# A decoder of two layers: weight loads issued inside the norms' blocks, the tokens loaded beside the identity, and three weights of the later layers loaded early and kept

## The chip, the core and the metric

The kernel runs on one core of a Trainium2 chip. The metric is the device time of one execution in microseconds (us), as a median of several runs. The engines are called PE (TensorE, matmuls), PEld (its weight loads), DVE (VectorE), ACT (ScalarE), POOL (GpSimd) and SP (SyncE, which here only issues DMAs); each runs its own list of instructions and waits for others on semaphores.

## What is computed

Tokens `x` (2048 of width 256) pass two decoder layers of three branches each; after every branch the sum of branch and input is normalised (mean 0, variance 1 over the width). Cut to what matters:

```python
x = _layernorm(x + mamba(x))            # own norm with gamma, beta; W_in (256x1024), W_x, W_dt, scan over 2048 steps, W_out
x = _layernorm(x + attend(x, ctx))      # ctx: 1601 rows of 256; one head; W_out
x = _layernorm(x + experts_top2(x))     # router_W (256x8), 8 experts, two for each token, weighted
x = _layernorm(x + attn_of_one(x))      # 2048 sequences of length 1: softmax is 1, so x @ wv.T @ wo.T and biases
x = _layernorm(x + attend16(x, ctx))    # 16 heads, causal; w_q, w_k, w_v, w_o (256x256 each)
x = _layernorm(x + experts_choice(x))   # Wg (8x256): each expert takes its 256 best tokens; W1, W2, W3
```

(The mamba branch adds its input itself, so the code doubles `x` there.)

## The kernel before

The program is a chain of stages, one after the other: `make_identity`, `load_tokens`, `state_space` (the mamba branch), then norm, `attend_context`, norm, `route_to_two`, norm, `self_attention_of_one`, norm, `attend_heads`, norm, `experts_choose`, and a last norm that writes the output. The tokens stay in SBUF as `X` (128 partitions, 16 tiles of 256), and each norm also leaves them turned as `xT`, from which the next stage's matmuls read.

A stage consists of one or more blocks (`with nc.Block()`). In a block every engine has its own list; at the block's end all engines wait for each other, and only then does any of them start on the next block. So an instruction in a block starts after the last instruction of all engines of the block before, and a block that holds nothing but DMA issues keeps the four other engines idle for as long as SP takes to issue them. No planner sets the order: each list is in the order of the code.

Loads of weights stand in four kinds of places. `loads_ahead` (L2525) allocates tiles that are kept for a later stage, and issues their DMAs on SP in a block of its own (L2529 to L2533); it doesn't wait for them to land. It is called for `mamba_first` (`w_in`, `w_x`, `w_dt`), `mamba_second` (`w_gate`), `one` (four tensors of the attention of length 1) and `ctx` (`contextT` of 1.6 MB and `w_outT`). `state_space` issues seven small parameter tensors and `w_out` in another block of that kind (L227 to L233), and `load_tokens` the tokens in four pieces in a third (L2540 to L2544). Thus one such block stands in front of everything, three more in front of the mamba norm, and two (`one`, `ctx`) in front of the norm after the mamba branch, `first_norm`. The third kind is a load at the head of the block that uses it: `attend_heads` loads `wq` (L1649), and its first matmuls (L1685) wait for it at L1680; `experts_choose` loads `wg` (L2185), DVE waits for it at L2317 and spreads it into `wg_rep` (L2318), and the scores' matmuls (L2236) wait for that. The fourth is a load inside a running block: `w_o` (L1821) in the large block of `attend_heads`.

`normalise` (L71) is one block. DVE computes the statistics (only the mamba norm does so itself, L114, four tiles as each piece of the tokens lands; the others find them made), then a short chain between DVE and ACT gives the reciprocal root and the shift (L116 to L128), then DVE and ACT normalise the tiles, PE turns them (L184) and DVE and ACT bring them to `xT`. In the mamba norm DVE and ACT wait for the parameters (L131, L151) behind the shift. SP has nothing to do in a norm, but in the last one, where it stores the output.

The first block of `attend_heads` (L1646) makes the queries: eight units of four matmuls with `wq`, each split by ACT and DVE (L1696 to L1709) into three bf16 parts, which SP stores to DRAM (L1616) as they come and then loads back in another layout (L1621). SP's first issues there are `wq` and four pieces of the keys (L1626).

Of the kernel before, what the change touches and what calls it, by code (L numbers as in the profile page):

```python
# [18 lines left out]
P = 128  # L19
S = 2048  # L20
D = 256
DB = D // P
TILES = S // P
GT = 4
# [19 lines left out]
def make_identity(nc, keep):  # L44
# [15 lines left out]
    return ident, built, eps, stats  # L60
# [10 lines left out]
def normalise(nc, name, X, xT, constants, to=None, affine=None, affine_loaded=None, arrived=None, out=None):  # L71
# [11 lines left out]
    with ExitStack() as ctx:  # L83
# [23 lines left out]
        with nc.Block() as block:  # L107
# [56 lines left out]

            if out is not None:
# [22 lines left out]
def state_space(nc, X, xT, constants, w, x_arrived):  # L188
# [13 lines left out]
    with ExitStack() as outer:  # L202
# [24 lines left out]
        with nc.Block() as block:  # L227
            @block.sync
            def _(sp):
                for to, what in ((gamma, "gamma"), (beta, "beta"), (conv_w, "conv_w"), (conv_b, "conv_b"), (b_dt, "b_dt"),  # L230
                                 (skip, "D_skip"), (a_log, "A_log")):
                    sp.dma_start(to[:], w[what]).then_inc(params, 16)
                sp.dma_start(w_out[:], w["W_out"]).then_inc(wide_loaded, 16)  # L233

        with ExitStack() as ctx:
            def sb(n, shape, dt_=F32):
                return ctx.enter_context(nc.sbuf_tensor(f"mamba_{n}", shape, dt_))

            loads, w_arrived = loads_ahead(nc, ctx, "mamba_first", {"w_in": w["W_in"][:, :, 0:DI], "w_x": w["W_x"], "w_dt": w["W_dt"]})  # L240
            w_in, w_x, w_dt = loads["w_in"], loads["w_x"], loads["w_dt"]
            loads, gate_arrived = loads_ahead(nc, ctx, "mamba_second", {"w_gate": w["W_in"][:, :, DI:2 * DI]})
# [3 lines left out]
                      affine_loaded=(params, PARAMS * 16), arrived=x_arrived)  # L246
# [1321 lines left out]
def attend_heads(nc, X, xT, ident, heads, w_qT, w_oT, K):  # L1568
# [22 lines left out]
    with ExitStack() as outer:  # L1591
# [3 lines left out]
        w_o = keep("w_o", [P, DB, D])  # L1595
# [3 lines left out]
        w_o_loaded = outer.enter_context(nc.semaphore("heads_w_o_loaded"))  # L1599
# [30 lines left out]
        with ExitStack() as ctx:  # L1630
            def sb(n, shape, dt=F32):
# [4 lines left out]
            wq = sb("wq", [P, DB, D])  # L1636
            rest = [sb(f"rest{h}", [P, 512]) for h in range(4)]
            product = [ctx.enter_context(nc.psum_tensor(f"heads_product{h}", [P, 512], F32)) for h in range(4)]
            loaded, product_ready, part1, rest1, part2, part3, zeroed = (
                sem(n) for n in ("loaded", "product_ready", "part1", "rest1", "part2", "part3", "zeroed"))  # L1640
# [5 lines left out]
            with nc.Block() as block:  # L1646
                @block.sync
                def _(sp):
                    sp.dma_start(wq[:], w_qT).then_inc(loaded, 16)  # L1649
# [29 lines left out]
                def _(pe):  # L1679
                    pe.wait_ge(loaded, 16)  # L1680
# [351 lines left out]
        with ExitStack() as ctx:  # L2032
# [5 lines left out]
            with nc.Block() as block:  # L2038
# [28 lines left out]
                def _(dve):  # L2067
# [5 lines left out]
                    dve.wait_ge(stats_left, TILES)  # L2073

def experts_choose(nc, X, xT, ident, w, rows_back):

# [576 lines left out]
```

## Time and profile before

| what | value |
|---|---|
| device time, median of 3 runs | 1971.98 us (1970.54 to 1972.75) |
| the profiled execution's own time | 1967.69 us |
| its span in the trace | 1966.0 us |
| busy PE, DVE, ACT, POOL | 85%, 58%, 45%, 30% of the span |
| mean granted clock of PE | 0.928 of full speed |

The span is the time from the first to the last instruction in the trace; 1.7 us of the execution's time lie around it. The profiled execution was 4.3 us shorter than the median of the three timed runs. Shares of busy time are means over stages that follow each other, so they say little on any one of them; what a stage is worth is read from its own stretch of the timeline: which engine starts when, and what it waited for in front of that.

### The profile page before, as it was taken

How to read it: one execution, taken by the hardware profiler on the slowest of the kernel's cores; microseconds unless marked ns; L12 is line 12 of the kernel's file. 1: busy time of each engine (PE TensorE's matmuls, PEld its weight loads, DVE VectorE, ACT ScalarE, POOL GpSimd, SP SyncE). 2: the span in 40 equal slices, each digit the busy share in tenths (PEclk: the TensorE clock that was granted, in tenths of full speed). 3: DMA queues.
4: the chain of work that ended last, by engine and by line, in shares of the span. 5: the costliest groups of instructions: out<-in, count | busy, mean ns of one | idle time of the engine just before them, and what ended most of it. 6: DMA issues, size and time to landing. Idle time of an engine off the chain costs nothing. (4 is left out here: it accounts for less than half of the span.)

```text
span 1966.0 us, 30635 instructions
## 1 busy us (share of the span) xinstructions
PE 1673.3 (85%) x9903; PEld 1146.0 (58%) x9904; DVE 1132.5 (58%) x2032; ACT 893.1 (45%) x1666; POOL 597.5 (30%) x451
## 2 busy tenths in 40 slices
PE   5988999999867999779999956699997999983593
PEld 3347777777656999569999954233332333352583
DVE  5557787878653444531111134787886888777213
ACT  2467777777403333534443422146664565641111
POOL 0009999999901110013333311110000001000241
PEclk9889999999988999889999978789998999985797
DMA  2005656565514000256777831520202002004264
GB/s 79 3 11 110 122 115 123 112 124 112 119 43 189 0 0 0 78 186 204 230 210 223 230 87 31 200 59 3 59 2 60 2 3 59 2 2 150 64 181 122
DMA packets 92930, 182.11 MB, mean 93 GB/s; under 512 B 14770, under 2 KB 54028, under 8 KB 87292
## 3 DMA queue, kind: packets, MB, share of 16 engines
q1 hardware_dynamic: 67020, 136.76, 21.5%
q0 software_dynamic: 25792, 43.85, 12.6%
q8 instruction: 65, 1.06, 0.2%
q14 instruction: 53, 0.43, 0.1%
HBM read 120.13 MB, written 31.09 MB: 77 GB/s over the span
## 5 line engine op out<-in xcount | busy, mean ns | idle before, releaser
L1980 DVE TENSOR_REDUCE heads_partial<-heads_round 128x1 f32<-128x401 f32 (+11 forms) x715 | 368.8, 576 | 81.4 <-PE heads_round L1884 45.3
L590 POOL TENSOR_TENSOR mamba_read<-mamba_state,mamba_c_all 128x1024 f32<-128x1024 f32 x128 | 323.7, 2748 | 153.3 <-DVE mamba_state L570 151.9
L1964 ACT ACTIVATE heads_probs<-heads_scores 128x1024 f32<-128x1024 f32 (+4 forms) x296 | 259.5, 917 | 218.3 <-PE heads_scores L1912 218.1
L570 DVE TENSOR_TENSOR_SCAN mamba_state<-mamba_decay,mamba_a_log,mamba_ring 128x512 f32<-128x512 f32 x192 | 230.9, 1262 | 57.8 <-ACT mamba_decay L533 32.9
L1884 PE MATMUL heads_round<-heads_k,heads_q 96*128 96x401 bf16 (+11 forms) x715 | 229.1, 361 | 24.8 <-DMA heads_q<-heads_q 11.7
L533 ACT ACTIVATE mamba_decay<-mamba_dt,mamba_rate 128x512 f32<-128x512 f32 x256 | 184.4, 720 | 104.2 <-DVE mamba_state L570 99.9
L477 PEld LDWEIGHTS mamba_ring<-mamba_diag_b,mamba_x 128*128 128x128 f32 x1536 | 180.0, 192 | 26.2 <-issue 21.7
L1884 PEld LDWEIGHTS heads_round<-heads_k,heads_q 96*128 96x128 bf16 x715 | 63.5, 98 | 219.9 <-DVE heads_partial L1980 157.1
L477 PE MATMUL mamba_ring<-mamba_diag_b,mamba_x 128*128 128x128 f32 x1536 | 181.2, 275 | 2.2 <-issue 2.2
L1912 PE MATMUL heads_scores<-heads_q,heads_k 99*128 99x512 bf16 (+4 forms) x592 | 165.4, 362 | 4.8 <-issue 4.8
L1864 POOL TENSOR_SCALAR_AFFINE_SELECT heads_probs<-heads_probs 128x512 f32<-128x512 f32 (+1 forms) x52 | 33.0, 634 | 436.9 <-ACT heads_probs L1964 436.9
L489 PE MATMUL mamba_y_ps<-mamba_read,ident 128*128 128x512 f32 x288 | 138.0, 602 | 31.6 <-POOL mamba_read L590 31.6
L1466 DVE TENSOR_TENSOR route_plain<-route_answer_ps,route_b 128x256 f32<-128x256 f32 x39 | 16.6, 425 | 236.3 <-PE route_answer_ps L1382 236.3
L1371 PEld LDWEIGHTS route_hiddenT_ps<-route_rowsT,route_W 128*128 128x128 f32 x1248 | 147.9, 195 | 3.7 <-issue 1.5
L1371 PE MATMUL route_hiddenT_ps<-route_rowsT,route_W 128*128 128x128 f32 x1248 | 148.5, 278 | 1.3 <-ACT route_rowsT L1410 1.2
L1929 PE MATMUL heads_mixed_ps<-heads_probs,heads_quad_values 128*32 128x512 f32 (+4 forms) x1184 | 145.1, 562 | 1.2 <-POOL heads_probs L1864 1.2
L1382 PE MATMUL route_answer_ps<-route_W,route_hiddenT 128*128 x624 | 141.2, 380 | 1.0 <-DVE route_answer L1470 1.0
L1382 PEld LDWEIGHTS route_answer_ps<-route_W,route_hiddenT 128*128 128x128 f32 x624 | 115.7, 190 | 15.3 <-issue 1.4
L1322 POOL DMA_INDIRECT route_rows_out<-route_answer,route_give x39 | 63.8, 1636 | 137.5 <-DVE route_answer L1470 133.4
L1410 ACT ACTIVATE route_rowsT<-route_turned_ps,route_ln_b,route_ln_g 128x128 f32<-128x128 f32 x78 | 31.4, 453 | 162.2 <-PE route_turned_ps L1363 162.2
L509 ACT ACTIVATE mamba_diag_b<-ident,mamba_b_col 128x128 f32<-128x128 f32 x256 | 98.4, 386 | 1.1 <-PEq L41 1.1
L489 PEld LDWEIGHTS mamba_y_ps<-mamba_read,ident 128*128 128x128 f32 x288 | 49.2, 191 | 71.8 <-POOL mamba_read L590 37.3
(463 smaller groups left out, 2673.3 us busy)
## 6 DMA issues: line engine op xcount, KB each, us to landing
route_W<-in_L_ffn_W_dram SPq DMA_DIRECT2D x39, 1024.0 KB, 5.0
mamba_inner<-mamba_read POOLq DMA_DIRECT2D x56, 512.0 KB, 5.4
mamba_c_all<-mamba_spread SPq DMA_DIRECT2D x64, 256.0 KB, 3.3
heads_q<-heads_q SPq DMA_DIRECT2D x20, 384.0 KB, 5.4
heads_k<-heads_k SPq DMA_DIRECT2D x20, 300.2 KB, 8.3
route_b<-in_L_ffn_b_dram SPq DMA_DIRECT2D x39, 128.0 KB, 3.2
choice_W<-in_L_ffn_W1T_dram SPq DMA_DIRECT2D x8, 512.0 KB, 3.7
choice_W<-in_L_ffn_W3T_dram SPq DMA_DIRECT2D x8, 512.0 KB, 4.6
```

What stands on the lines that cost most here:

```text
L477: last = nc.tensor.matmul(to[:, tb * P:(tb + 1) * P], dtxT(c, tb)[:, m * P:(m + 1) * P], diag_b[k % DIAGS][:, tb, :], start=True, stop=True)
L489: last = nc.tensor.matmul(y_ps[:, m0 + e, :], ident[:], read[p % READS][:, e, :], start=(n == 0), stop=(n == NS - 1), skip_group_check=True)
L533: nc.scalar.activation(decay[u % DECAYS][:], dt[:, m, c * C:(c + 1) * C], ACT.Exp, scale=rate[:, m, n:n + 1]).then_inc(decay_ready, 1)
L570: nc.vector.tensor_tensor_scan(state[p % STATES][:, u % PAIR, :], decay[u % DECAYS][:], ring[:, slot_of_unit[u] % RING, :], carry[:, n, m: ...
L590: nc.gpsimd.tensor_tensor(read[p % READS][:], state[p % STATES][:], c_all[k % 2][:].unsqueeze(1).broadcast_to([P, PAIR, C]), ALU.mult).the ...
L1371: last = nc.tensor.matmul(hiddenT_ps[h][:, f, :], W1[h][:, b, f * P:(f + 1) * P], rowsT[h][:, b, :], start=(b == 0), stop=(b == DB - 1))
L1382: last = nc.tensor.matmul(answer_ps[:, 0:D], hiddenT[h][:, f, :], W2[:, bass.ds(e * FB + f, 1), :].rearrange("p a b -> p (a b)"), start=(f ...
L1884: last = nc.tensor.matmul(to[:, 0:size], queries[h][j][0:ROWS, t * P:(t + 1) * P], keys[h][j][0:ROWS, c0:c0 + size], start=True, stop=not ...
L1912: last = nc.tensor.matmul(scores[p][0:m, e, c:512], keys[h][j][:, k * P:k * P + m], queries[h][j][:, g * GS + c:(g + 1) * GS], start=True, ...
L1929: last = nc.tensor.matmul(mixed_ps[j * VW:(j + 1) * VW, c:512], quad_values[h][0:m, k, j, :], probs[u % 2][0:m, j, c:512], start=(k == 0), ...
L1964: nc.scalar.activation(probs[u % 2][0:m, 2 * p:2 * p + 2, c:512], scores[p][0:m, :, c:512], ACT.Exp, scale=SCALE).then_inc(probs_ready, 1)
L1980: V.reduce_max(partial[:, j * GT + t, c:c + 1], source[:, 0:size], AX_X).then_inc(piece_done, 1)
```

## The change

`loads_ahead` no longer issues: it returns the list of its DMAs. `normalise` takes such a list (`loads`), and SP issues it at the start of the norm's block, beside the norm's own work. `make_identity` issues the tokens on SP in the block in which POOL makes the identity; `load_tokens` and the block of the parameters are gone. So six blocks that held only DMA issues disappear: four at the start (tokens, parameters and `w_out`, `mamba_first`, `mamba_second`) and two ahead of `first_norm` (`one`, `ctx`). In the mamba norm SP issues the parameters, `w_in`, `w_x`, `w_dt`, `w_gate` and last `w_out`; in `first_norm` `contextT` and `w_outT` come first, then `one`, then a new group `late`: `wq`, `wo` and `wg`, which stay in SBUF until `attend_heads` and `experts_choose` use them. The loads of these three in their own stages are gone, and the waits for them are now waits for `late_arrived`.

```diff
-def make_identity(nc, keep):
+def make_identity(nc, keep, X, x):
...
+    arrived = [keep.enter_context(nc.semaphore(f"tokens_arrived{g}")) for g in range(GROUPS)]
     with nc.Block() as block:
+        @block.sync
+        def _(sp):
+            for g in range(GROUPS):
+                sp.dma_start(X[:, g * GT:(g + 1) * GT, :], x[:, g * GT:(g + 1) * GT, :]).then_inc(arrived[g], 16)
+
         @block.gpsimd
...
-def normalise(nc, name, X, xT, constants, to=None, affine=None, affine_loaded=None, arrived=None, out=None):
+def normalise(nc, name, X, xT, constants, to=None, affine=None, affine_loaded=None, arrived=None, out=None, loads=()):
...
+            if loads:
+                @block.sync
+                def _(sp):
+                    for where, what, landed in loads:
+                        sp.dma_start(where, what).then_inc(landed, 16)
...
-        with nc.Block() as block:
-            @block.sync
-            def _(sp):
-                for to, what in ((gamma, "gamma"), (beta, "beta"), (conv_w, "conv_w"), (conv_b, "conv_b"), (b_dt, "b_dt"),
-                                 (skip, "D_skip"), (a_log, "A_log")):
-                    sp.dma_start(to[:], w[what]).then_inc(params, 16)
-                sp.dma_start(w_out[:], w["W_out"]).then_inc(wide_loaded, 16)
...
             normalise(nc, "mamba_norm", X, xT, constants, to=normed, affine=(gamma, beta),
-                      affine_loaded=(params, PARAMS * 16), arrived=x_arrived)
+                      affine_loaded=(params, PARAMS * 16), arrived=x_arrived,
+                      loads=param_issues + first_issues + second_issues + [(w_out[:], w["W_out"], wide_loaded)])
...
-                    sp.dma_start(wq[:], w_qT).then_inc(loaded, 16)
                     load_keys(sp, 0, 0)
...
-                    pe.wait_ge(loaded, 16)
+                    pe.wait_ge(*w_arrived)
...
-                    sp.dma_start(w_o[:], w_oT).then_inc(w_o_loaded, 16)
...
-                    sp.dma_start(wg[:], w["WgT"]).then_inc(loaded, 16)
...
-                    dve.wait_ge(loaded, 16)
+                    dve.wait_ge(*wg_arrived)
...
     tensors = {n: keep.enter_context(nc.sbuf_tensor(f"{name}_{n}", list(what.shape), F32)) for n, what in loads.items()}
-    with nc.Block() as block:
-        @block.sync
-        def _(sp):
-            for n, what in loads.items():
-                sp.dma_start(tensors[n][:], what).then_inc(arrived, 16)
-    return tensors, (arrived, 16 * len(loads))
...
+    issues = [(tensors[n][:], what, arrived) for n, what in loads.items()]
+    return tensors, (arrived, 16 * len(loads)), issues
...
-        x_arrived = load_tokens(nc, keep, X, a["x"])
...
+        late, late_arrived, late_issues = loads_ahead(nc, keep, "late", {"wq": a["L1_xattn_w_qT"], "wo": a["L1_xattn_w_oT"], "wg": a["L1_ffn_WgT"]})
...
-            normalise(nc, "first_norm", X, xT, constants)
+            normalise(nc, "first_norm", X, xT, constants, loads=context_issues + one_issues + late_issues)
```

In the lists of SP below a branch stands at the start of a block and another at its end, so two branches in a row are a boundary between two blocks. At the start of the program SP's list, before (from the last of the seven parameters, `a_log`, on):

```order
L232 DMA mamba_a_log<-in_L_attn_A_log_dram 128x64
L233 DMA mamba_w_out<-in_L_attn_W_out_dram 128x1024
L227 UNCONDITIONAL_BRANCH
L2530 UNCONDITIONAL_BRANCH
L2533 DMA mamba_first_w_in<-in_L_attn_W_in_dram 128x2x512
L2533 DMA mamba_first_w_x<-in_L_attn_W_x_dram 128x192
L2533 DMA mamba_first_w_dt<-in_L_attn_W_dt_dram 16x512
L2529 UNCONDITIONAL_BRANCH
L2530 UNCONDITIONAL_BRANCH
L2533 DMA mamba_second_w_gate<-in_L_attn_W_in_dram 128x2x512
L2529 UNCONDITIONAL_BRANCH
```

and with the change, from the same parameter on:

```order
L175 DMA mamba_a_log<-in_L_attn_A_log_dram 128x64
L175 DMA mamba_first_w_in<-in_L_attn_W_in_dram 128x2x512
L175 DMA mamba_first_w_x<-in_L_attn_W_x_dram 128x192
L175 DMA mamba_first_w_dt<-in_L_attn_W_dt_dram 16x512
L175 DMA mamba_second_w_gate<-in_L_attn_W_in_dram 128x2x512
L175 DMA mamba_w_out<-in_L_attn_W_out_dram 128x1024
L113 UNCONDITIONAL_BRANCH
```

The parameters and weights are now issued in one block, the norm's own, in one run of twelve, with `w_out` last; before, the norm's block came after the last row of the first list.

SP's list ahead of and in `first_norm`, before (L694 begins `attend_context`):

```order
L2530 UNCONDITIONAL_BRANCH
L2533 DMA one_wv<-in_L_attn_wv_dram 128x512
L2533 DMA one_woT<-in_L_attn_woT_dram 128x512
L2533 DMA one_bv<-in_L_attn_bv_dram 128x2
L2533 DMA one_bo<-in_L_attn_bo_dram 128x2
L2529 UNCONDITIONAL_BRANCH
L2530 UNCONDITIONAL_BRANCH
L2533 DMA ctx_contextT<-in_contextT_dram 128x3202
L2533 DMA ctx_w_outT<-in_L_xattn_W_outT_dram 128x512
L2529 UNCONDITIONAL_BRANCH
L694 UNCONDITIONAL_BRANCH
```

and with the change:

```order
L172 UNCONDITIONAL_BRANCH
L175 DMA ctx_contextT<-in_contextT_dram 128x3202
L175 DMA ctx_w_outT<-in_L_xattn_W_outT_dram 128x512
L175 DMA one_wv<-in_L_attn_wv_dram 128x512
L175 DMA one_woT<-in_L_attn_woT_dram 128x512
L175 DMA one_bv<-in_L_attn_bv_dram 128x2
L175 DMA one_bo<-in_L_attn_bo_dram 128x2
L175 DMA late_wq<-in_L_xattn_w_qT_dram 128x512
L175 DMA late_wo<-in_L_xattn_w_oT_dram 128x512
L175 DMA late_wg<-in_L_ffn_WgT_dram 128x16
L113 UNCONDITIONAL_BRANCH
L701 UNCONDITIONAL_BRANCH
```

The context comes first in its list, the weights of the later layers last, and all nine stand in the norm's block.

SP's list at the start of `attend_heads`, before:

```order
L1315 UNCONDITIONAL_BRANCH
L1647 UNCONDITIONAL_BRANCH
L1649 DMA heads_wq<-in_L_xattn_w_qT_dram 128x512
L1626 DMA heads_k_0<-heads_k 96x1601
L1626 DMA heads_k_1<-heads_k 96x1601
L1626 DMA heads_k_2<-heads_k 96x1601
L1626 DMA heads_k_3<-heads_k 96x1601
L1616 DMA heads_q<-heads_parts 128x2x512
```

and with the change:

```order
L1322 UNCONDITIONAL_BRANCH
L1651 UNCONDITIONAL_BRANCH
L1631 DMA heads_k_0<-heads_k 96x1601
L1631 DMA heads_k_1<-heads_k 96x1601
L1631 DMA heads_k_2<-heads_k 96x1601
L1631 DMA heads_k_3<-heads_k 96x1601
L1621 DMA heads_q<-heads_parts 128x2x512
```

The load of `wq` is gone from the list; the keys are SP's first issue there, and the matmuls' wait is for a load issued in `first_norm`.

## Rows read from the trace of the kernel before

**Rows 1.** The page, part 1: busy time, share of the span and instructions by engine.
```profile
PE 1673.3 (85%) x9903; PEld 1146.0 (58%) x9904; DVE 1132.5 (58%) x2032; ACT 893.1 (45%) x1666; POOL 597.5 (30%) x451
```

**Rows 2.** Timeline of the first 100 us: start us, duration us, engine, line, operation.
```profile
0.82 0.20 POOL L54 MEMSET ident<- 128x128 f32 x1 [0.29 <-POOLq L2644]
...
2.07 1.82 SPq L2544 DMA_DIRECT2D X<-in_x_dram  x4
...
7.19 0.43 SPq L232 DMA_DIRECT2D mamba_a_log<-in_L_attn_A_log_dram  x1
...
10.66 0.55 SPq L2533 DMA_DIRECT2D mamba_second_w_gate<-in_L_attn_W_in_dram  x1
...
11.90 5.32 DVE L114 BATCH_NORM_STATS2 stats<-X 128x6 f32<-128x256 f32 x16 [11.90 <-PEq L2529]
...
18.80 0.18 DVE L128 SCALAR_TENSOR_TENSOR mamba_norm_shift<-mamba_norm_mean,mamba_norm_rstd 128x16 f32<-128x16 f32 x1
...
27.71 27.70 PE L284 MATMUL mamba_ps<-xT,mamba_first_w_in 128*128 128x512 f32 x64 [1.91 <-PEq L41]
```

**Rows 3.** The line that issues the tokens (L2544): from issue to landing.
```profile
DMA to landing us min/median/max: 4.2/5.4/6.7
```

**Rows 4.** DMA issues of the first 40 us: KB each, median us to landing.
```profile
mamba_second_w_gate<-in_L_attn_W_in_dram SPq DMA_DIRECT2D x1, 512.0 KB, 4.4
...
mamba_a_log<-in_L_attn_A_log_dram SPq DMA_DIRECT2D x1, 32.0 KB, 4.3
```

**Rows 5.** Timeline from 575 to 612 us: the loads, the first norm and what follows.
```profile
582.14 0.34 SPq L2533 DMA_DIRECT2D one_wv<-in_L_attn_wv_dram  x1
...
584.30 0.33 SPq L2533 DMA_DIRECT2D ctx_contextT<-in_contextT_dram  x1
...
585.54 0.19 DVE L116 TENSOR_TENSOR first_norm_mean<-stats 128x16 f32<-128x16 f32 x1 [4.31 <-PEq L2529]
...
596.88 2.88 ACT L825 ACTIVATE ctx_keys_high<-ctx_contextT 128x3202 fp32r<-128x3202 f32 x1 [1.58 <-PEq L41]
```

**Rows 6.** DMA issues from 575 to 612 us, to landing.
```profile
ctx_contextT<-in_contextT_dram SPq DMA_DIRECT2D x1, 1601.0 KB, 6.6
...
ctx_w_outT<-in_L_xattn_W_outT_dram SPq DMA_DIRECT2D x1, 256.0 KB, 7.3
```

**Rows 7.** Timeline from 1205 to 1250 us: start of the attention with 16 heads.
```profile
1219.28 0.20 POOL L1660 MEMSET heads_ident_b<- 128x128 bf16 x1 [62.98 <-POOLq L41]
...
1219.68 1.83 SPq L1626 DMA_DIRECT2D heads_k<-heads_k  x4
...
1221.96 15.70 PE L1685 MATMUL heads_product<-xT,heads_wq 128*128 128x512 f32 x32 [4.43 <-DMA heads_wq<-in_L_xattn_w_qT_dram]
...
1225.58 0.60 ACT L1696 ACTIVATE heads_parts<-heads_product 128x512 bf16<-128x512 f32 x1 [7.85 <-PE heads_product L1685]
...
1229.34 8.02 SPq L1616 DMA_DIRECT2D heads_q<-heads_parts  x12
```

**Rows 8.** DMA issues from 1215 to 1275 us, to landing.
```profile
heads_k<-heads_k SPq DMA_DIRECT2D x4, 300.2 KB, 4.5
```

**Rows 9.** By stretch: length, busy PE PEld DVE ACT POOL, granted clock, DMA share, GB/s.
```profile
1218.30:1222.00 3.70, 0.04 (x1) 0.04 (x1) 0.00 (x0) 0.00 (x0) 2.44 (x6) 1.00 0.41 139
1222.00:1225.60 3.60, 3.60 (x5) 1.54 (x6) 0.00 (x0) 0.02 (x1) 3.48 (x3) 0.53 0.95 271
```

**Rows 10.** Timeline from 1760 to 1785 us: start of the second expert layer.
```profile
1771.50 0.13 POOL L2196 IOTA choice_part_i<- 128x1 int32 x1 [38.16 <-POOLq L41]
...
1773.05 0.36 DVE L2318 COPY choice_wg_rep<-choice_wg 128x256 f32<-128x256 f32 x1 [2.60 <-DMA choice_wg<-in_L_ffn_WgT_dram]
...
1773.46 9.65 PE L2236 MATMUL choice_score_ps<-xT,choice_wg_rep 128*128 128x512 f32 x16 [3.75 <-DVE choice_wg_rep L2318]
```

**Rows 11.** By stretch, columns as above: the scores of the expert layer.
```profile
1771.70:1778.50 6.80, 5.04 (x6) 2.18 (x7) 4.34 (x27) 0.60 (x1) 1.72 (x10) 0.50 0.86 283
```

**Rows 12.** By stretch, columns as above: a product of the mamba branch.
```profile
82.00:113.00 31.00, 31.00 (x38) 11.82 (x37) 9.40 (x4) 16.65 (x9) 0.00 (x0) 0.50 0.00 0
```

More of the change, by code:

```diff
@@ L225, in state_space @@
         y = dtx
-        with nc.Block() as block:
-            @block.sync
-            def _(sp):
-                for to, what in ((gamma, "gamma"), (beta, "beta"), (conv_w, "conv_w"), (conv_b, "conv_b"), (b_dt, "b_dt"),
-                                 (skip, "D_skip"), (a_log, "A_log")):
-                    sp.dma_start(to[:], w[what]).then_inc(params, 16)
-                sp.dma_start(w_out[:], w["W_out"]).then_inc(wide_loaded, 16)
+        param_issues = [(to[:], w[what], params) for to, what in ((gamma, "gamma"), (beta, "beta"), (conv_w, "conv_w"), (conv_b, "conv_b"),
+                                                                  (b_dt, "b_dt"), (skip, "D_skip"), (a_log, "A_log"))]
         with ExitStack() as ctx:
@@ L238, in sb @@
                 return ctx.enter_context(nc.sbuf_tensor(f"mamba_{n}", shape, dt_))
-            loads, w_arrived = loads_ahead(nc, ctx, "mamba_first", {"w_in": w["W_in"][:, :, 0:DI], "w_x": w["W_x"], "w_dt": w["W_dt"]})
+            loads, w_arrived, first_issues = loads_ahead(nc, ctx, "mamba_first", {"w_in": w["W_in"][:, :, 0:DI], "w_x": w["W_x"], "w_dt": w["W_dt"]})
             w_in, w_x, w_dt = loads["w_in"], loads["w_x"], loads["w_dt"]
-            loads, gate_arrived = loads_ahead(nc, ctx, "mamba_second", {"w_gate": w["W_in"][:, :, DI:2 * DI]})
+            loads, gate_arrived, second_issues = loads_ahead(nc, ctx, "mamba_second", {"w_gate": w["W_in"][:, :, DI:2 * DI]})
             w_gate = loads["w_gate"]
@@ L1565, in _, with attend_heads @@
                 act.wait_ge(rows_kept, GROUPS)
-def attend_heads(nc, X, xT, ident, heads, w_qT, w_oT, K):
+def attend_heads(nc, X, xT, ident, heads, wq, w_o, w_arrived, K):
     constants, ident = ident, ident[0]
@@ L2073, in _, with experts_choose @@
                     dve.wait_ge(stats_left, TILES)
-def experts_choose(nc, X, xT, ident, w, rows_back):
+def experts_choose(nc, X, xT, ident, w, wg, wg_arrived, rows_back):
     constants, ident = ident, ident[0]
-    E = w["WgT"].shape[-1]
+    E = wg.shape[-1]
     HF = w["W1T"].shape[-1]
@@ L2162, in experts_choose @@
             sum_ps = turned[0][:, 0, :].rearrange("p (t e) -> p t e", t=TILES)
[L2163 to L2164 removed]
+            wg_ready, scores_ready, scores_kept, made, same_ready, top_read = (
+                sem(n) for n in ("wg_ready", "scores_ready", "scores_kept", "made", "same_ready", "top_read"))
             chained, enough_ready, nibble_ready, top_ready, top_all_ready, top_turned, top_kept = (
@@ L2577, in program @@
         normalise(nc, "one_norm", X, xT, constants)
-        attend_heads(nc, X, xT, constants, heads, a["L1_xattn_w_qT"], a["L1_xattn_w_oT"], a["contextT"].shape[-1])
+        attend_heads(nc, X, xT, constants, heads, late["wq"], late["wo"], late_arrived, a["contextT"].shape[-1])
         normalise(nc, "heads_norm", X, xT, constants)
         rows_back = [keep.enter_context(nc.semaphore(f"rows_back{g}")) for g in range(GROUPS)]
-        experts_choose(nc, X, xT, constants, weights("L1_ffn", "WgT", "W1T", "W2T", "W3T"), rows_back)
+        experts_choose(nc, X, xT, constants, weights("L1_ffn", "W1T", "W2T", "W3T"), late["wg"], late_arrived, rows_back)
         normalise(nc, "last_norm", X, None, constants, arrived=rows_back, out=out.rearrange("a (t p) d -> p (a t) d", p=P))
```

28 lines of the change are left out of this document (7 added, 21 removed).

## The prediction

> **What bounds the kernel now.** I read the page's shares first: PE is busy for 85% of the span, DVE for 58% [rows 1]. That does not make PE the bound everywhere, since the stages follow one another and each has its own limit. So the second view was the timeline, around the loads that the change touches, and what counts there is what each engine's first instruction in a block waited for. The reader is to see three things. At the start no engine computes until 11.90 us: SP issues 16 DMAs in four blocks, and DVE's first statistics come only after the last of them, the load of `w_gate` at 10.66 [rows 2]. At 582 us the same happens again: from SP's first issue at 582.14 to DVE's first instruction of the norm at 585.54 every engine but SP is idle [rows 5]. And in two later stages PE's first matmul waits for a weight: in the attention with 16 heads POOL begins at 1219.28 and PE at 1221.96, for `wq` [rows 7]; in the second expert layer POOL begins at 1771.50, DVE, which waits for `wg`, at 1773.05, and PE behind it at 1773.46 [rows 10]. In all four places nothing else computes that could hide the wait, so what is taken off there comes off the end. The third view, landings of DMAs, says whether the loads would still be there in time [rows 3, 4, 6, 8]; the fourth, the granted clock by stretch, what PE does after a gap [rows 9, 11, 12].
>
> **The change part by part.**
>
> *The start.* The tokens are issued in the block where POOL makes the identity, which begins at about 0.82, POOL's first instruction there, instead of 2.07 [rows 2]: 1.25 us earlier. The fourth piece is issued some 1.4 us behind the first (1.82 for four) and takes at most 6.7 to land [rows 3], so before all tokens lay in SBUF at 3.5 + 6.7 = 10.2, and now at about 8.9. DVE no longer stands behind SP's blocks; it takes each piece as it lands, and the last four tiles cost 4 x 5.32 / 16 = 1.3 [rows 2]. Its statistics end at 8.9 + 1.3 = 10.2 instead of 11.90 + 5.32 = 17.2: a gain of 7.0, if the rest keeps up. The rest is: the parameters, for which DVE and ACT wait behind the shift. The shift ends 18.98 - 17.22 = 1.8 behind the statistics, now at 12.0. The last parameter (`a_log`) was issued at 7.19 and landed 4.3 later, at 11.5 [rows 2, 4]; its place in SP's list behind the tokens, one block's boundary included, is as before, so it lands 1.25 earlier, at 10.2, with 1.8 to spare. `w_in` is now issued right behind it, and even the last load of all of before, `w_gate`, landed at 10.66 + 4.4 = 15.1 [rows 2, 4], while PE's first product, 7.0 earlier, starts at 27.71 - 7.0 = 20.7 [rows 2]. `w_out`, now last, is used 500 us later. SP's twelve issues in the norm cost nothing: they run beside it. Bounds for the start: 7.0 above; below 5.2, if the parameters use up their 1.8 and as much again (third rival).
>
> *first_norm.* Its block now begins where the block of `one` began, at 582.14 instead of 585.54: 3.4 [rows 5]. SP issues nine DMAs there instead of none. The context is the first of them, so it goes from 584.30 to about 582.2; with the landing of 6.6, and 7.3 for `w_outT` [rows 6], it is there by 590, while its first reader moves from 596.88 to 593.5 [rows 5]: 3.5 to spare. Behind it come `one` and `late`, 1 MB more, beside the norm; no engine waits for them for hundreds of us. So 3.4, and nothing below it short of the context using up its 3.5.
>
> *wq.* PE starts with the block, at 1219.28 instead of 1221.96: 2.7 [rows 7]. The gap in front of it shrinks, and that touches the clock. SP issues the keys 0.4 earlier, the last at about 1221.1, landing 4.5 later at 1225.6 [rows 7, 8], so stores and keys share the DMA engines for 0.9 at most. Wait to wait the rest of the block hangs on these stores and moves with them. Taken: 4.6; bounds 1.8 (clock not back, 0.9 lost) and 4.6.
>
> *w_o.* One issue fewer in the middle of a long block, where SP then waits for the engines: nothing.
>
> *wg.* DVE spreads it at the block's start, 1771.50 instead of 1773.05: 1.5 for PE's scores [rows 10], which ACT and DVE follow. The clock was 0.50 from 1771.7 on [rows 11], and the gap that remains (3.75 - 1.5) is longer than the one above, so I leave it there. Bounds 1.5 and, at full speed for the first four matmuls as above, 3.4.
>
> *Sum:* 7.0 + 3.4 + 4.6 + 1.5 = 16.5. Against the profiled execution's own 1967.69 that is 1951.2; it was 4.3 shorter than the median of the runs, and a median is what is forecast: 1971.98 - 16.5 = **1955.5**.
>
> **The rivals.**
>
> *The clock does not come back for the first product* (gain 14.6, **1957.4**). For it: PE still idles ahead of that product, and in the expert layer the clock fell as well [rows 11]. Against: the gap is 1.7 instead of 4.4.
>
> *The parameters are late* (gain 14.7, **1957.3**). The tokens, parameters and weights of the mamba branch are now in the queue within 8 us of each other, and if they share the DMA engines evenly the parameters land with the bulk. Before, the whole set took from 2.07 to 15.1, 13.0 us; starting at 0.82 it ends at 13.8, and DVE's first normalised tile would wait until then instead of 12.0: 1.8 lost. Against it: `a_log` landed at 11.5, when the last of the weights behind it was already issued (10.66), and took no longer than that one, 4.3 against 4.4 [rows 2, 4]. The Trainium skill (DMA: Bandwidth & Descriptors, "Issuing engines are not separate DMA queues") says that all DMAs run on the same 16 engines and interleave; by that rule this is the case to expect, and it speaks against putting loads beside each other.
>
> *More clock comes back* (gain 18.4, **1953.6**): the scores of the expert layer too run at full speed from their start.
>
> *Slower: the first product is throttled.* PE's first product (64 matmuls, 27.70 us at full speed) now starts at 20.7. Were the clock at its lower level in it throughout, it would take 55.4 and cost up to 27.7: 1955.5 + 27.7 = **1983.2**. It decides from a loss of 20.4 on (16.5 and the 3.9 that make 0.2%), thus if the lower level holds for 41 us of that product; between 12.6 and 20.4 the time is within 0.2% of before. For it: further on in this very branch PE is busy without a pause for 31 us at clock 0.50 [rows 12]. Against: the same 32 transposes of the norm run ahead of the product as before, and then it ran at full speed from its first matmul (0.43 each).
>
> That the change doesn't do what it says is bounded by the lists of SP: the loads stand where the text says.
>
> **How the numbers follow.** The forecast 0.52; clock not back 0.22; parameters late 0.10; more clock 0.09; throttled product 0.07, of which 0.03 slower by over 0.2% and 0.03 within it. The range: the least gain is 5.2 + 3.4 + 1.8 + 1.5 = 11.9, or 1960.1; the most 18.4, or 1953.6. The three runs of before spread over 2.2 us, and I add about that on either side: 1951 to 1962. It holds all but the throttled product and a tail. 0.2% of the time is 3.9 us, about what a measurement of this kernel can tell from no change: faster 0.94, same 0.03, slower 0.03.
>
> **What would show it.** Right: DVE's first statistics near 5 us, and the shift near 12; the first product of the mamba branch near 20.7; first_norm without a pause in front, ACT's first read of the context 11.3 us behind DVE's first instruction there, as before (596.88 - 585.54); PE's first query matmul within 0.2 us of POOL's first instruction of that block, with a first unit of some 1.7 us and the stores 4.6 us sooner after the block's start; `wg_rep` at once. Wrong at the start, if DVE waits between the shift and its first normalised tile; wrong at wq, if the first unit still takes 3.6 us or the stores stretch; wrong as a whole, if the stretches between these four places, which the change does not touch, move by more than 2 us together, which the clock alone could do.

## The result: 22.9 us faster, more than the range allowed

The changed kernel took 1948.39 us (median of four runs, 1943.53 to 1950.01) beside 1971.26 for the kernel before: ratio 0.9888, 95% interval 0.9872 to 0.9904. It is faster, as forecast, but by 22.9 us and not by 16.5, and below the range's lower end of 1951. A second series gave 0.9886 (0.9869 to 0.9903).

The profile after has a span of 1941.8 us, 24.2 less than before. Page, part 1 (compare [rows 1]):

```profile
PE 1664.0 (86%) x9903; PEld 1141.3 (59%) x9904; DVE 1131.3 (58%) x2032; ACT 893.5 (46%) x1666; POOL 597.6 (31%) x451
```

The same number of instructions ran, with 9 us less busy time on PE; the mean granted clock was 0.933 instead of 0.928, which makes about that much. Now the four places. Timeline of the start (start us, duration, engine, line, operation; compare [rows 2]):

```profile
0.82 1.81 SPq L56 DMA_DIRECT2D X<-in_x_dram  x4
...
5.19 5.35 DVE L120 BATCH_NORM_STATS2 stats<-X 128x6 f32<-128x256 f32 x16 [5.19 <-DMA X<-in_x_dram]
...
5.88 0.43 SPq L175 DMA_DIRECT2D mamba_a_log<-in_L_attn_A_log_dram  x1
...
8.77 0.61 SPq L175 DMA_DIRECT2D mamba_w_out<-in_L_attn_W_out_dram  x1
...
12.12 0.17 DVE L134 SCALAR_TENSOR_TENSOR mamba_norm_shift<-mamba_norm_mean,mamba_norm_rstd 128x16 f32<-128x16 f32 x1
12.33 1.09 ACT L161 ACTIVATE mamba_x<-X,mamba_norm_shift,mamba_norm_rstd 128x256 f32<-128x256 f32 x2 [0.53 <-DVE mamba_norm_shift L134]
...
21.14 7.10 PE L291 MATMUL mamba_ps<-xT,mamba_first_w_in 128*128 128x512 f32 x16 [1.91 <-PEq L41]
```

DVE waits for the tokens themselves, the first tiles are normalised right behind the shift (no wait for parameters), and the product starts at 21.14 at full speed (16 matmuls in 7.10, 0.44 each) instead of 27.71: 6.6. The timeline at first_norm (compare [rows 5]):

```profile
576.63 0.34 SPq L175 DMA_DIRECT2D ctx_contextT<-in_contextT_dram  x1
...
576.68 0.19 DVE L122 TENSOR_TENSOR first_norm_mean<-stats 128x16 f32<-128x16 f32 x1 [0.95 <-PEq L41]
...
587.81 2.88 ACT L832 ACTIVATE ctx_keys_high<-ctx_contextT 128x3202 fp32r<-128x3202 f32 x1 [1.87 <-PEq L41]
```

DVE's idle time ahead of the norm is 0.95 instead of 4.31, a gain of 3.4, and the context is there when ACT comes, 11.1 us behind DVE (11.3 before). The start of the attention with 16 heads, and behind it the stretches of its first and second unit (length, busy PE PEld DVE ACT POOL, granted clock, DMA share, GB/s; compare [rows 7, 9]):

```profile
1211.76 0.20 POOL L1663 MEMSET heads_ident_b<- 128x128 bf16 x1 [63.77 <-POOLq L41]
...
1211.80 10.52 PE L1688 MATMUL heads_product<-xT,late_wq 128*128 128x512 f32 x20 [1.90 <-PEq L41]
...
1215.08 0.60 ACT L1699 ACTIVATE heads_parts<-heads_product 128x512 bf16<-128x512 f32 x1 [4.99 <-PE heads_product L1688]
...
1219.15 3.43 SPq L1621 DMA_DIRECT2D heads_q<-heads_parts  x6
```
```profile
1211.80:1215.10 3.30, 3.30 (x5) 1.51 (x6) 0.00 (x0) 0.02 (x1) 3.03 (x6) 0.58 0.73 189
1215.10:1219.00 3.90, 3.90 (x9) 1.62 (x9) 1.85 (x3) 1.78 (x4) 3.73 (x4) 0.92 0.64 158
```

The wait for `wq` is gone (0.04 us between POOL and PE), but the first unit still took 3.28, at a mean clock of 0.58: the clock did not stay up. (In the gap of 1.90 ahead of it the granted clock was 1.00, as it was in the longer gap of before.) The stores start 1219.15 - 1211.76 = 7.4 behind the block's start instead of 10.1: 2.7. The start of the second expert layer, and its scores (compare [rows 10, 11]):

```profile
1751.45 0.13 POOL L2196 IOTA choice_part_i<- 128x1 int32 x1 [38.01 <-POOLq L41]
1751.47 0.29 DVE L2318 COPY choice_wg_rep<-late_wg 128x256 f32<-128x256 f32 x1 [1.04 <-PEq L41]
...
1751.82 5.42 PE L2236 MATMUL choice_score_ps<-xT,choice_wg_rep 128*128 128x512 f32 x12 [2.11 <-DVE choice_wg_rep L2318]
```
```profile
1751.00:1761.00 10.00, 7.13 (x16) 2.96 (x16) 6.71 (x30) 2.39 (x4) 1.92 (x11) 1.00 0.89 295
```

`wg_rep` comes at once (1.5), and here the clock did come back: 1.00 against 0.50. From the start of the norm's last transpose to DVE's first instruction that reads all the scores (`choice_flags`) it is 11.78 us instead of 15.13, so 3.4 in all.

The four places give 6.6 + 3.4 + 2.7 + 3.4 = 16.1 of the 24.2. The other 8.1 are more than covered by a stretch that the change does not touch, the main loop of the heads: from PE's first score matmul to its last it took 433.9 us instead of 442.9. The loop has two passes (two times four heads each). 2.6 of the 9.0 lie ahead of the second pass's first score matmul, where the clock had been lower (0.970 against 0.984); they are this one profile's, since in a second profile of the kernel before (below) the same stretch took 221.5 instead of 224.5, against 221.9 and 220.5 in two of the changed one. 6.4 lie in the second pass, from its first score matmul to its last: 218.4 us before, 212.0 after.

### The profile page after: what moved, and what is told of

Its sections match the earlier page's. It is cut to its first block and busy times, and to the rows that moved or that the text cites. A ratio compares the mean times of both kernels' runs of the same rounds, so it can differ in the third digit from the quotient of the medians.

```text
span 1941.8 us, 30569 instructions
## 1 busy us (share of the span) xinstructions
PE 1664.0 (86%) x9903; PEld 1141.3 (59%) x9904; DVE 1131.3 (58%) x2032; ACT 893.5 (46%) x1666; POOL 597.6 (31%) x451
## 3 DMA queue, kind: packets, MB, share of 16 engines
q0 software_dynamic: 25792, 43.85, 12.9%
```

## Experiments

At the start I had two theories for the loop. **F**: VectorE's instructions come late at the second pass, and how late depends on how the program lies or on chance (in the trace of before DVE idles 5.56 us after one reduce of that pass, waiting for nothing the profile shows). **W**: the load of `w_o` inside the heads does it. The rows of before, where `issue` stands for a wait whose end no event of the profile explains:

```profile
1514.91 0.65 DVE L1980 TENSOR_REDUCE heads_partial<-heads_round 128x1 f32<-128x470 f32 x1 [5.84 <-PE heads_round L1884]
1521.12 3.02 DVE L1980 TENSOR_REDUCE heads_partial<-heads_round 128x1 f32<-128x512 f32 x5 [5.56 <-issue]
```

**The parts, each alone, and `w_o` put back.** The first three are the kernel before with one part of the change; the fourth is the changed kernel with

```diff
-    late, late_arrived, late_issues = loads_ahead(nc, keep, "late", {"wq": ..., "wo": ..., "wg": ...})
+    late, late_arrived, late_issues = loads_ahead(nc, keep, "late", {"wq": ..., "wg": ...})
...
                     for n in range(len(parts), 2 * len(parts)):
                         store_queries(sp, n)
+                    sp.dma_start(w_o[:], w_oT).then_inc(w_o_loaded, 16)
```

The start: 

> The kernel before with the first part of the change alone: tokens loaded beside the identity, the mamba loads issued in the block of the first norm. My sum for this part is 7.0 us, so a ratio of about 0.9965 (1964 to 1965 us). Of the 9 us that the changed kernel gained inside the main loop of the heads and that I did not forecast, theory F (VectorE's instructions come late at the loop's second pass, 5.56 us in the kernel before, and how late hangs on how the program lies or on chance) lets part of it appear here too: up to 16 us together, ratio 0.992, with VectorE's wait at the second pass below 1 us in the profile. Theory W (the load of w_o inside the heads did it) forbids it: 7.0 us alone and the wait of some 5.5 us is still there.

The loads of first_norm: 

> The kernel before with the loads of first_norm alone moved into the norm's block (contextT, w_outT and the four weights of layer one's attention). My sum for it is 3.4 us, ratio 0.9983. Theory F allows up to 9 us more in the heads' loop, ratio down to 0.994; theory W forbids it: VectorE's wait of some 5.5 us at the second pass stays.

The three weights: 

> The kernel before with wq, w_o and wg loaded early, in a load block of their own behind that of layer one, and kept. My sum: wq 4.6 and wg 1.5, 6.1 us, ratio 0.9969; by the profile of the changed kernel rather 2.7 for wq, 1.5 for wg and some 2 of clock behind wg. Theory W (w_o out of the heads is what frees the main loop) adds the 9 us here, ratio 0.992, and no VectorE wait over 1 us at the second pass. Theory F leaves it open. A block more at first_norm may cost up to 0.5 us.

`w_o` back: 

> The changed kernel with only w_o loaded inside the heads, at the place where the kernel before loaded it. Theory W: the 9 us of the heads' loop are lost again, ratio to the kernel before about 0.993, and VectorE's wait of some 5.5 us at the second pass is back in the profile. Theory F and chance: as the changed kernel, 0.987 to 0.990, since one load fewer in a late place does not lengthen or shorten any block of VectorE.

| kernel | median us (before: 1968.43) | ratio, interval | loop us | second pass us |
|---|---|---|---|---|
| start_alone | 1959.13 | 0.9958 (0.9944 to 0.9971) | 434.7 | 214.1 |
| norm_alone | 1966.68 | 0.9990 (0.9974 to 1.0006) | 437.4 | 215.7 |
| late_alone | 1959.06 | 0.9958 (0.9944 to 0.9972) | 437.8 | 213.9 |
| wo_back | 1951.05 | 0.9911 (0.9883 to 0.9940) | 436.7 | 212.1 |

W falls: with `w_o` back the second pass is as short as in the changed kernel, and every single part shortens it. The wait of DVE was still there in some of them, but at other places. Of the two theories F is left.

**`w_o` alone, `wq` and `wg` alone, and both kernels again.** The first moves only `w_o` into an early block (`loads_ahead(nc, keep, "late", {"wo": ...})`), the second only the other two; the last two are unchanged. W2 is W, with the order of the loads as its mechanism; C is chance.

> The kernel before with one change: w_o, the heads' output weights, is loaded early in a block of its own and no longer inside the heads. My sum gave it nothing. Theory W2 (the order of the loads in the heads decides how late VectorE's instructions come at the loop's second pass: in the four profiles with w_o in the heads it waited 5.6, 5.9, 3.4 and 1.6 us there, in the two without it not at all) gives 3 to 6 us, ratio 0.997 to 0.9985, and a profile without that wait. Theory C (chance from execution to execution) gives 0 within 1.5 us, ratio 0.999 to 1.001, and the wait may be there or not.

> The kernel before with wq and wg alone loaded early, in one block of their own; w_o stays in the heads. My sum: 4.6 + 1.5 = 6.1 us, ratio 0.9969. Theory W2: about 9.4 us (the three together) less what w_o alone brings, so 4 to 6 us, ratio 0.997 to 0.998, with VectorE's wait at the second pass in the profile. Theory C: the same 9 us as the three together, ratio 0.9955.

> The changed kernel once more, for its own spread and a second profile. If the profiled execution of the change was an ordinary one, the main loop of the heads takes 434 us again (442.9 in the profile of before) with no wait of VectorE at the second pass. If it was a lucky one, the loop takes 436 to 440 us. Ratio to before 0.987 to 0.990 on either theory.

> The kernel before once more, for a second profile. If the 442.9 us of the heads' main loop in the first one were the rule, they are here again, with a clock of 0.50 for some 15 us at the second pass. If they were chance, the loop takes 435 to 440 us as in the four kernels with one part of the change, and other stages are longer instead.

`w_o` alone: 0.9989 (0.9977 to 1.0002), no wait; the two others: 0.9951 (0.9935 to 0.9968), no wait either, with `w_o` in the heads: W2 falls as well. The second passes were 214.5 and 213.5. The kernel before took 218.5 in its second profile (loop 440.0), the changed one 213.7 (loop 434.2), so C falls too: the 218 belong to the kernel before. DVE's timeline there (before, again), and the clock of the stretches (columns as above):

```profile
1509.69 0.61 DVE L2019 TENSOR_TENSOR heads_attended<-heads_round,heads_share 128x64 f32 x4
1516.97 0.65 DVE L1980 TENSOR_REDUCE heads_partial<-heads_round 128x1 f32<-128x470 f32 x1 [6.67 <-PE heads_round L1884]
1522.06 3.02 DVE L1980 TENSOR_REDUCE heads_partial<-heads_round 128x1 f32<-128x512 f32 x5 [4.44 <-issue]
```
```profile
1515.00:1520.00 5.00, 2.95 (x7) 0.64 (x5) 0.65 (x1) 2.50 (x3) 0.64 (x1) 0.50 0.97 252
1520.00:1525.00 5.00, 2.19 (x9) 0.84 (x13) 2.94 (x5) 0.81 (x1) 0.03 (x1) 0.50 0.04 12
1525.00:1530.00 5.00, 5.00 (x36) 1.89 (x28) 2.64 (x7) 1.29 (x3) 1.25 (x2) 0.77 0.01 3
```

One reduce, then 4.44 us of nothing ("issue"), while PE, which needs DVE to free its PSUM tiles, idles 3.9 and its clock stays at the lower level. In the changed kernel (first profile):

```profile
1500.75 0.65 DVE L1982 TENSOR_REDUCE heads_partial<-heads_round 128x1 f32<-128x470 f32 x1 [5.46 <-PE heads_round L1886]
1501.71 2.95 DVE L1982 TENSOR_REDUCE heads_partial<-heads_round 128x1 f32<-128x512 f32 x5 [0.32 <-PE heads_round L1886]
1505.00 0.56 DVE L1982 TENSOR_REDUCE heads_partial<-heads_round 128x1 f32<-128x384 f32 x1 [0.35 <-PE heads_round L1889]
1507.08 3.05 DVE L1982 TENSOR_REDUCE heads_partial<-heads_round 128x1 f32<-128x384 f32 x6 [1.52 <-PE heads_round L1889]
```
```profile
1500.00:1505.00 5.00, 5.00 (x25) 1.86 (x24) 3.59 (x6) 3.56 (x4) 1.14 (x2) 0.76 0.89 240
1505.00:1510.00 5.00, 4.16 (x32) 1.71 (x30) 3.48 (x7) 1.72 (x4) 0.76 (x2) 1.00 0.04 11
```

Seven reduces and only then a pause, of 1.52. Now I counted VectorE's instructions ahead of its loop body in each built program. A load block has two on VectorE, and the table made theory **P** (position):

| kernels | body starts at | reduces before the pause | pause us |
|---|---|---|---|
| before, twice | 1488 | 1 | 5.56, 4.44 |
| norm_alone (2 blocks fewer) | 1484 | 3 | 3.43 |
| start_alone (4 fewer) | 1480 | 5 | 3.48 |
| changed kernel, wo_back (6 fewer) | 1476 | 7 | 1.52, 1.59 |
| late_alone, wo_alone, wqwg_alone (1 more) | 1490 | | none of this kind |

A reduce has two instructions in that list. For 3.48 and 1.52 the profile names PE as the releaser; that PE stood still with DVE is how I read it. In the changed kernel's second profile the eighth reduce came only 13.5 us behind PE's last matmul of the first pass, and the one wait to be seen is 1.85 for PE after six reduces, which other profiles have too. Two readings in the text for `w_o` alone were off: its 5.9 us for the start alone is the wait ahead of the first reduce, and the changed kernel was not without a wait, it had the 1.52.

Each of these pauses ended 12.9 to 14.0 us after PE's last matmul of the first pass. So a piece of VectorE's program ends at a fixed count, the next one comes into use some 13 us into the pass, and the change moved the loop so that more of it stood in the piece that was already there. The rows put that end at 1490: 7 reduces ahead of it from 1476, 5 from 1480, 3 from 1484, 1 from 1488. In the kernels whose body starts at 1490 the loop's start would then stand in a new piece, with no end to cross early in the pass, and DVE ran on from its first reduce (the three weights alone):

```profile
1510.55 0.65 DVE L1975 TENSOR_REDUCE heads_partial<-heads_round 128x1 f32<-128x470 f32 x1 [5.11 <-PE heads_round L1879]
1511.60 2.61 DVE L1975 TENSOR_REDUCE heads_partial<-heads_round 128x1 f32<-128x512 f32 x4 [0.41 <-PE heads_round L1879]
```

**The position alone, and the loads held.** Two kernels move only the position, by waits in VectorE's list of the query block; two let SP hold the bulk loads of the next heads:

```diff
+                    for _ in range(4):          # 24 in the changed kernel
+                        dve.wait_ge(part1, N)
```
```diff
                             sp.wait_ge(quad_done, i * 2 + (h + 1))
+                            sp.wait_ge(piece_done, i * (2 * PIECES) + ((h + 1) * PIECES + len(first) + ROUND + 12))
                             load(i * 2 + (h + 2), h)
```

> The kernel before with two more instructions on VectorE ahead of the heads' main loop (waits on a count that has long been reached), nothing else. Theory P: VectorE's loop body starts at instruction 1488 of its program in the kernel before and its instructions run out after one reduce of the second pass; in the kernels whose body starts at 1484, 1480 and 1476 they run out after 3, 5 and 7 reduces, one reduce later for each two instructions fewer, and the next piece lands some 13 us after TensorE's first pass ended in all of them. With the body at 1490, as in the three kernels with one load block more, they run out ahead of the first reduce: no wait inside, the second pass 213 to 215 us instead of 218.4, the time 4 us shorter, ratio 0.9975 to 0.9985. Theory C (chance, or the moved loads): second pass 218, ratio 1.000.

> The changed kernel with twelve such instructions, so that VectorE's loop body starts at 1488 again, as in the kernel before; every load of the change stays where it is. Theory P: VectorE stalls after one reduce of the second pass for 4 to 6 us, the second pass takes 217 to 219 us (212.0 and 213.7 in the changed kernel), and the time is 4 to 6 us longer than the changed kernel's: ratio to before 0.9905 to 0.992. Theory C: 212 to 214 us and a ratio of 0.988 to 0.989.

> The kernel before with the bulk loads of the next quads (heads_q and heads_k, 2.7 MB at the end of a pass) held until VectorE has done twelve reduces of that pass. Theory P says that VectorE's instructions come late because these loads fill the DMA engines: without them the wait after one reduce falls below 2 us, TensorE's own issue wait at the start of the pass (4.8 us) shrinks too, and the second pass takes 210 to 214 us instead of 218.4: ratio 0.996 to 0.998. If the late instructions have nothing to do with the loads, both waits stay, and the loads, issued later, gain nothing: 1.000 or a little above.

> The changed kernel with the same loads held in the same way, a candidate for a better kernel. Theory P: TensorE's issue wait at the second pass shrinks from some 4.8 us to 2 to 3, VectorE's wait after seven reduces (1.5 us) goes, and the second pass takes 208 to 212 us: 1 to 4 us under the changed kernel, ratio to before 0.9865 to 0.988. If the loads are not the cause: as the changed kernel, 0.988 to 0.989.

| kernel | median us (before: 1970.40) | ratio, interval | second pass us |
|---|---|---|---|
| before_pad2 | 1963.82 | 0.9972 (0.9956 to 0.9988) | 215.0 |
| after_pad12 | 1961.16 | 0.9937 (0.9909 to 0.9964) | 221.5 |
| before_hold | 1962.02 | 0.9957 (0.9942 to 0.9971) | 212.9 |
| after_hold | 1946.89 | 0.9887 (0.9865 to 0.9909) | 212.4 |

All four bear out P in what DVE does, but not in every size. Four waits that do nothing (two instructions in the built program) make the kernel before faster by 5.5 us (0.28%, interval 0.12 to 0.44). The same kind of wait takes nearly half of the changed kernel's gain away, with every load where the change put it; its DVE ran out ahead of the first reduce, and the pause was 12.72 where I had expected 4 to 6 behind one reduce:

```profile
1500.01 0.61 DVE L2023 TENSOR_TENSOR heads_attended<-heads_round,heads_share 128x64 f32 x4
1513.35 3.11 DVE L1984 TENSOR_REDUCE heads_partial<-heads_round 128x1 f32<-128x470 f32 x5 [12.72 <-issue]
```

And with the loads held no wait of DVE for `issue` is left; what remains in the kernel before is 1.07 us, for PE, after the first reduce. The changed kernel with the hold missed its forecast: its pause went and PE's issue wait at the pass's start fell from 5.00 to 3.48, but the second pass was no shorter than without (212.0 and 213.7), and the time not lower. DVE and SP in the kernel before with the hold:

```profile
1515.10 0.65 DVE L1981 TENSOR_REDUCE heads_partial<-heads_round 128x1 f32<-128x470 f32 x1 [3.51 <-PE heads_round L1885]
1516.81 2.95 DVE L1981 TENSOR_REDUCE heads_partial<-heads_round 128x1 f32<-128x512 f32 x5 [1.07 <-PE heads_round L1885]
1520.31 1.02 DVE L1981 TENSOR_REDUCE heads_partial<-heads_round 128x1 f32<-128x384 f32 x2 [0.54 <-PE heads_round L1888]
```
```profile
1523.75 1.71 SPq L1621 DMA_DIRECT2D heads_q<-heads_q  x4
1525.50 2.00 SPq L1626 DMA_DIRECT2D heads_k<-heads_k  x4
```

The DMA queues show what is late. First the kernel before (again), 1507 to 1524 us, then the one with the hold, 1508 to 1521 (queue, kind: packets, MB, share of 16 engines):

```profile
q1 hardware_dynamic: 896, 2.80, 59.0%
q8 instruction: 2, 0.03, 0.8%
q14 instruction: 3, 0.02, 0.5%
```
```profile
q8 instruction: 2, 0.03, 1.0%
q14 instruction: 3, 0.02, 0.7%
```

The same five packets of instructions move in both, once between 896 packets of heads and once alone. Their times say whose they are. The second packet of q14 behind PE's last matmul of the first pass, in the kernel before (again) at 1520.0 to 1520.5, and in the one with the hold at 1514.8 to 1515.8:

```profile
q14 instruction: 1, 0.01, 4.8%
```
```profile
q14 instruction: 1, 0.01, 2.3%
```

In all eight profiles that have a pause of this kind (the two with waits in the changed kernel included), DVE goes on 1.55 to 1.67 us after the end of this packet. It ends 11.2 to 12.5 us behind PE's last matmul of the first pass where the loads run, and 5.1 to 5.4 where they are held. In the four kernels whose body starts at 1490 it is as late (11.8 to 12.5), but DVE does not wait for it: its first reduce comes 1.7 to 1.9 us after the first packet. And PE's first matmul of the second pass comes 1.66 to 1.80 us after the end of the first packet of q8 behind the first pass, in all seventeen profiles. So I read q14 as VectorE's instructions and q8 as TensorE's, and the loads delay both.

The Trainium skill (Runtime: NRT & Kernel Launch, "Instruction fetch mechanics") says that a long program is streamed into the engine in blocks of 256 instructions over a DMA queue of its own, and that crossing a block's end is mostly hidden. Blocks with a queue of their own is what these rows and the table look like; that it is hidden holds for VectorE here only while no bulk load runs, with pauses of 1.5 to 12.7 us otherwise. PE's own issue wait at the pass's start shrank with the hold as well, from 4.59 (before, again) to 3.37, and does not go.

**What is left of the change without the collision.** The two kernels with the hold again, and half as many waits in the changed one.

> The kernel before with the bulk loads held, once more and beside the changed kernel with the same hold, to size what the change is worth when VectorE's late instructions are taken out of both. Theory P: some 8 us under the kernel before (ratio 0.9945 to 0.997), and 15 to 17 us over the changed kernel with the hold, which is my forecast of 16.5 for the four places without the heads' loop. If the change gains in the loop by something else than late instructions, the two differ by 20 us or more.

> The changed kernel with the bulk loads held, once more. Theory P: 15 to 17 us under the kernel before with the hold; against the changed kernel (1947.3 to 1948.4) equal within 2 us, since there VectorE's instructions reach past the wait: ratio to before 0.987 to 0.9895.

> The changed kernel with half as many instructions put ahead of VectorE's loop as in the run with twelve, which stalled 12.7 us ahead of the first reduce where I had expected 4 to 6 us behind it. If each wait that I wrote is one instruction of its own (the program shows two waits on one), the body now starts where that of the kernel before did: a wait of 4 to 6 us after one reduce, second pass 217 to 219 us, ratio 0.9905 to 0.992. If two share one, it starts at 1482: a wait of 2 to 4 us after four reduces, second pass 213 to 216 us, ratio 0.988 to 0.990.

Beside 1968.76 for the kernel before, the kernel before with the hold took 1960.37 (0.9964, 0.9951 to 0.9977), the changed one with the hold 1946.69 (0.9890, 0.9873 to 0.9906). So the change is worth 13.7 us here and 1962.02 - 1946.89 = 15.1 in the first series, where it no longer shifts a collision; with four runs of the changed one in each, that spread over 10.3 and 2.4 us, neither is sure to better than some microseconds. The hold itself gives the kernel before 8.4 us in both series and the changed one nothing (0.9887 and 0.9890 against 0.9888 and 0.9886): it is not a faster version, though its second pass took 210.0 in this series. With half the waits (1951.18, 0.9910, 0.9892 to 0.9927) the pause stands after three reduces:

```profile
1506.38 1.84 DVE L1984 TENSOR_REDUCE heads_partial<-heads_round 128x1 f32<-128x470 f32 x3 [6.32 <-PE heads_round L1888]
1511.46 3.65 DVE L1984 TENSOR_REDUCE heads_partial<-heads_round 128x1 f32<-128x512 f32 x7 [3.25 <-issue]
```

Twelve waits moved the pause from seven reduces to three, 24 to none. By the count in the built program (one instruction for two waits, the body at 1482 and 1488) it should have been four and one. One more instruction ahead of the loop than counted would give both: the body begins with an instruction that is no reduce, and at an end of 1490 a start at 1483 leaves room for three reduces and one at 1489 for none. It would also leave the kernel before with four waits without a pause. That fits, but no run shows such an instruction. What is settled is the direction: from seven reduces ahead of the pause down to none, the pause grows from 1.5 to 12.7 us and the second pass from 212 to 221.5.

## Why the prediction missed

**The step that failed** is the last claim, that the stretches between the four places move by no more than 2 us together; the sum has nothing for them. The text took out six blocks and priced each where it stood. But a block is also instructions in the engines' lists, and twelve fewer of them moved VectorE's loop against the pieces in which its program arrives. In the kernel before that loop stood at a bad place: PE waited 5 us for a DVE that had no instructions, and PE's clock stayed low meanwhile. The second pass went from 218.4 and 218.5 to 212.0 and 213.7, which is what the kernel before takes with the loads held (212.9 and 213.2). The trace of before had the row (one wait of DVE for "issue", 5.56 us), and the prediction did not read that far from the change. As for the kernel's own time, holding the loads gives it back 8.4 us, of which 5.4 are in the second pass (218.4 to 213.0); for the other 3 no place was found, but of the two intervals (5.7 to 11.4, and 4.5 to 9.6) one holds 5.4 and the other nearly does.

**The four terms**, on the other hand, sum to 16.1 in the profile, and to 13.7 and 15.1 in the two timed pairs, for 16.5. Point by point:

- Start: 7.0 forecast, 6.6 measured. The statistics ended at 10.5 instead of 10.2. The parameters were not late, as one rival (0.10) would have it, though all these loads share the queue.
- first_norm: 3.4 and 3.4. Alone it was measured at 2.0 us by the ratio (interval -1.2 to 5.1), less than its own term and the 2.7 of its second pass make; this stays open.
- wq: 4.6 forecast, 2.7 measured. The step "I take it that the clock stays up" failed in the changed kernel, and the first rival (0.22) had it right: the first unit took 3.28 and not 1.7. Seven profiles of kernels without the six blocks agree (a first unit of 2.9 to 3.4 us, and 27.5 to 28.0 from the norm's first transpose to ACT's last instruction on the query parts). In the two with `wq` early but the six blocks kept, the first unit took 1.99 and the same stretch 26.0 and 26.1, so there the clock did stay up. The gap ahead of PE's first matmul was 1.79 there and 1.90 in the changed kernel; whether these 0.1 us decide it, or what stands ahead of the gap, was not found.
- wg: 1.5 forecast, 3.4 measured, 1.5 of wait and the rest clock, as the rival with more clock said (0.09). It is less sure than it looks: of the seven profiles without the six blocks three have the 11.8 and four 12.6 or 12.7, and the kernel before with the hold once, and `w_o` alone, had 12.6 for the 15.1 with `wg` where it was.
- w_o: nothing, and alone it measured 0.9989 (0.9977 to 1.0002). That kernel also has one block more, and VectorE's loop at 1490 (second pass 214.5), so it does not price the load itself.
- The first product was not throttled (16 matmuls in 7.10).

So in the profile two errors on the clock, of nearly 2 us each, cancelled; that the four terms came so near the forecast is luck. The miss of 6.4 us is the heads' loop: 22.9 us less the 8.4 that the hold gives the kernel before is 14.5, somewhat under the forecast.

## What to carry to other kernels

Taking a block out, or putting one in, shifts the later instructions of the engines. Before you price a change, look through the whole trace for a wait for nothing ("issue") of several microseconds, above all where a long loop body starts again beside a bulk load: such a wait may go or come with any edit, and a gain from it isn't the edit's own. To tell them apart, hold the bulk load in both kernels, or add idle instructions to one.

## What the runs showed that I had not expected

- A packet of VectorE's instructions beside 2.8 MB of loads arrived so late that DVE paused up to 12.72 us; without the loads no such pause was left (above).
- One program spreads by 10 us from execution to execution (25 runs of the kernel before: 1962.93 to 1973.48). Part of it has a place: from the first transpose of the mamba norm to the first matmul of the scan's ring it is 116.8 us in the first profile of the kernel before and 120.6 in the second, and 116.8 and 120.6 in the two of the changed kernel. The granted clock from 28 to 60 us was 1.00 in the first and 0.95 in the second profile of before, but 1.00 in both of the changed kernel, so what makes the difference stays open.
